# A graph and expert kernel: one pass moved from VectorE to ScalarE, one Exp moved forward, and a DMA transpose replaced by TensorE transposes

## The chip, the cores and the metric

The kernel runs on one core of a Trainium2 chip. The metric is the device time of one execution in microseconds, lower is better. All times below are of that one core.

## The reference

A node matrix x (6250 x 768, float32) goes through two residual blocks:

```python
x = x + gnn(layernorm(x), W1, b1, W2, b2, edge_index)   # two GCN convolutions, relu between them
x = x + soft_moe(layernorm(x), phi, scale, w1, b1, w2, b2)

# gnn, twice: h = x @ W ; out = segment_sum(h[src] * dinv[src] * dinv[dst], dst) + b   (100,000 edges + self loops)
# soft_moe:
xn, phin = l2norm(x), scale * l2norm(phi)
logits = xn @ phin                                # 6250 x (32 experts x 32 slots = 1024)
d_w = softmax(logits) over the 32 slots of one expert
c_w = softmax(logits) over all 1024 slots
slots = d_w.T @ xn                                # 1024 x 768
eo = gelu(slots_e @ w1_e + b1_e) @ w2_e + b2_e    # per expert
out = c_w @ eo                                    # 6250 x 768
```

## The kernel before

The 6250 rows are cut into 49 blocks of 128. A float32 value is carried as two float16 halves, a high one (the rounded value) and a low one (the value less the high half), and a product of two such values is three float16 matmuls (high-high, high-low, low-high). So every operand is made by one pass that writes the high half and another that needs the high half and writes the low one. Each engine has its own instruction stream in the order in which it is written, and they meet at semaphores. The stages run one after another, with a barrier between them:

- `first_layer` (tiles `a_...`, lines 814 to 1025): for each of 49 bins, GpSimd gathers 17 sets of 128 rows by indirect DMA into `ring`; TensorE adds them up with a selection matrix (`steps`, L995), transposes the result v (`turn(v2)`, L983), multiplies by W1 (`product`, L976), transposes h (`turn(h2)`, L983) and multiplies by W2 (L976). TensorE's order in one round is: product with W2 of bin i-2, steps 0 to 4, transposes of v, steps 5 to 8, product with W1, steps 9 to 13, transposes of h, steps 14 to 16. Between the product with W1 and the transposes of h, VectorE makes `u` (product times a factor plus bias, L961), ScalarE makes the high half of h with a Relu of `u` (L905), VectorE makes relu(u) in float32 into `tmp` (L963) and then the low half from `tmp` and the high half (L966).
- `second_layer` (tiles `m_...`, lines 1028 to 1385): the same gathering and selection (L1329), then layernorm, transposes of the high half (L1373) and of the low half (L1381) of xn through one PSUM tile `ps_t`, the logits (L1357), both softmaxes, and the sum of d_w.T @ xn over all bins in six units a bin (L1344), which VectorE adds into `slots` (`add`, L1217). On TensorE the six units lie between steps: steps 0-1, unit 0, 2-4, unit 1, 5-7, unit 2, transposes of high, 8-10, unit 3, transposes of low, 11-13, unit 4, 14-16, unit 5. A unit may only start when VectorE has added the unit two before it, since there are two PSUM buffers. ScalarE's order in one round includes: Exp for the 32-wise softmax (L1182), copy of the high transposes out of PSUM into `xT` (L1186), Exp for the 1024-wise softmax with its sum (L1189), cast of d_w (L1193). The low transposes wait for the copy L1186, as they reuse `ps_t`.
- `experts` (tiles `e_...`): the 32 experts' two small matmuls, fed by weight loads.
- `combine` (tiles `c_...`, lines 1526 to 1626): `eo` is split into halves `eh` and `el` (L1586, L1597). For each of the 49 blocks, SyncE's queue reads the block of c_w (128 x 2048 float16, both halves) with a DMA that transposes it (L1566) into `cT`, and reads the block of x (L1568); TensorE does 48 matmuls (L1623); VectorE scales the product and adds x (L1607); SyncE stores it (L1573). `cT`, `xb`, `ob` and the PSUM tile have two buffers each.

The `wait(engine, semaphore, value)` helper waits only when the value is above zero; `rounds` runs the first and last rounds unrolled and the rest in a loop.

Of the kernel before, what the change touches and what calls it, by code (L numbers as in the profile page):

```python
# [6 lines left out]
F16 = mybir.dt.float16  # L7
# [5 lines left out]
P = 128  # L13
# [83 lines left out]
def gnn_ffn(nc, x, src, dst, W1, b1, W2, b2, phi, scale, w1, eb1, w2, eb2, out):  # L97
    src_pad = nc.dram_tensor("src_pad", (QC * P, P), I32).ap()
    dst_pad = nc.dram_tensor("dst_pad", (QC * P, P), I32).ap()
    tab_dram = nc.dram_tensor("tab_dram", (QC * P, 4), I32).ap()  # L100
    table1 = nc.dram_tensor("table1", (NBR * P, 2 * D), F16).ap()
    table2 = nc.dram_tensor("table2", (NBR * P, 2 * D), F16).ap()
    x_pad = nc.dram_tensor("x_pad", (NBR * P, D), F32).ap()
    x2_dram = nc.dram_tensor("x2_dram", (NBR * P, D), F32).ap()
    cw_dram = nc.dram_tensor("cw_dram", (NBR * P, 2 * K), F16).ap()

    with ExitStack() as top:
        def sb(name, shape, dt):
            return top.enter_context(nc.sbuf_tensor(name, shape, dt))

        ident16 = sb("ident16", [P, P], F16)
        valid = sb("valid", [P, NB], F32)
        iota_x = sb("iota_x", [P, P, CW], F16)
        dloc = sb("dloc", [P, NT + CW - CT], F16)
        idx = sb("idx", [P, NT], I32)
        tab = sb("tab", [1, 4 * NBR], I32)
        dinv = sb("dinv", [P, NBR], F32)
        dinv_as = sb("dinv_as", [P, NBR], F32)
        dinv_s2 = sb("dinv_s2", [P, NBR], F32)
        dinv_g = sb("dinv_g", [P, NBR], F32)  # L120
        lnf = sb("lnf", [P, NBR], F32)
        lnb = sb("lnb", [P, NBR], F32)
        with ExitStack() as early:
            xs = early.enter_context(nc.sbuf_tensor("xs", [P, NBR, D], F32))
            prepare(nc, x, src, dst, src_pad, dst_pad, tab_dram, x_pad, xs, dloc, idx, tab, dinv, dinv_as,
                    lnf, lnb, valid, ident16, iota_x)
            first_table(nc, xs, lnf, lnb, table1)
        slots = sb("slots", [P, DC, K], F32)
        with ExitStack() as mid:
            phi_h = mid.enter_context(nc.sbuf_tensor("phi_h", [P, DC, K], F16))  # L130
            phi_l = mid.enter_context(nc.sbuf_tensor("phi_l", [P, DC, K], F16))
            brow2 = mid.enter_context(nc.sbuf_tensor("brow2", [P, D], F32))
            scl = mid.enter_context(nc.sbuf_tensor("scl", [P, 1], F32))
            with ExitStack() as conv:
                def sbc(name, shape, dt):
                    return conv.enter_context(nc.sbuf_tensor(name, shape, dt))

                W1s = (sbc("W1h", [P, DC, D], F16), sbc("W1l", [P, DC, D], F16))
                W2s = (sbc("W2h", [P, DC, D], F16), sbc("W2l", [P, DC, D], F16))
                brow1 = sbc("brow1", [P, D], F32)  # L140
                inv1 = sbc("inv1", [P, 1], F32)
                out2 = sbc("out2", [P, 1], F32)
                constants(nc, W1, b1, W2, b2, phi, scale, W1s, W2s, brow1, brow2, inv1, out2, dinv, dinv_s2, dinv_g,
                          phi_h, phi_l, scl)
                first_layer(nc, table1, table2, W1s, W2s, brow1, inv1, out2, idx, dloc, tab, dinv_as, dinv_s2, ident16, iota_x)
            second_layer(nc, table2, idx, dloc, tab, dinv_g, brow2, valid, phi_h, phi_l, scl, slots, ident16, iota_x,
                         x_pad, x2_dram, cw_dram)
        with ExitStack() as late:
            eo = late.enter_context(nc.sbuf_tensor("eo", [P, KC, D], F32))
            experts(nc, w1, eb1, w2, eb2, slots, eo, ident16)  # L150
            combine(nc, eo, cw_dram, x2_dram, out)


def prepare(nc, x, src, dst, src_pad, dst_pad, tab_dram, x_pad, acc, dloc, idx, tab, dinv, dinv_as,
# [657 lines left out]
def first_layer(nc, table, table2, W1s, W2s, brow, inv, out2, idx, dloc, tab, dinv_as, dinv_s2, ident16, iota_x):  # L812

    with ExitStack() as ctx:
# [35 lines left out]
        with nc.Block() as block:  # L850
# [25 lines left out]
            def _(act):  # L876
# [6 lines left out]
                for i in range(NBR + 1):  # L883
# [15 lines left out]
                    if i < NBR:  # L899
                        act.wait_ge(v_turned, i + 1)  # L900
                        wait(act, prod2, i)
                        nc.scalar.activation(vT[:, 0, :], ps_t[:, 0, 0:D], ACT.Copy).then_inc(vt_hi, 1)
                        act.wait_ge(biased, i + 1)
                        wait(act, h_turned, i)
                        nc.scalar.activation(h2[:, 0, :], u[:, :], ACT.Relu, scale=dinv_s2[:, bass.ds(b, 1)]).then_inc(h_hi, 1)  # L905
                        act.wait_ge(h_turned, i + 1)
                        act.wait_ge(prod1, i + 1)
                        nc.scalar.activation(vT[:, 0, :], ps_t[:, 0, 0:D], ACT.Copy).then_inc(ht_hi, 1)  # L908

            @block.vector  # L910
            def _(v):
# [20 lines left out]
                for i in range(NBR + 1):  # L932
# [22 lines left out]
                    if i < NBR:  # L955
# [3 lines left out]
                        v.wait_ge(prod1, i + 1)  # L959
                        wait(v, h_lo, i)  # L960
                        v.scalar_tensor_tensor(u[:, :], ps_o[:, 0:D], inv[:, 0:1], brow[:, :], ALU.mult, ALU.add).then_inc(biased, 1)  # L961
                        v.wait_ge(biased, i + 1)
                        v.tensor_scalar(tmp[:, :], u[:, :], dinv_s2[:, bass.ds(b, 1)], 0.0, ALU.mult, ALU.max).then_inc(h_f, 1)  # L963
                        v.wait_ge(h_f, i + 1)
                        v.wait_ge(h_hi, i + 1)
                        v.tensor_tensor(h2[:, 1, :], tmp[:, :], h2[:, 0, :], ALU.subtract).then_inc(h_lo, 1)  # L966
                        v.wait_ge(h_turned, i + 1)
                        v.tensor_copy(vT[:, 1, :], ps_t[:, 1, 0:D]).then_inc(ht_lo, 1)

# [61 lines left out]
def second_layer(nc, table, idx, dloc, tab, dinv_g, brow, valid, phi_h, phi_l, scl, slots, ident16, iota_x, x_pad, x2_dram, cw_dram):  # L1031

    with ExitStack() as ctx:
# [85 lines left out]
        with nc.Block() as block:  # L1119
# [35 lines left out]
            def _(act):  # L1155
# [5 lines left out]
                for i in range(1, NBR + 2):  # L1161
# [18 lines left out]
                    if 0 <= k < NBR:  # L1180
                        act.wait_ge(shifted, k + 1)
                        nc.scalar.activation(dwf[:, :], dwf[:, :], ACT.Exp).then_inc(expd, 1)  # L1182
                    if 0 <= j < NBR:
                        act.wait_ge(hi_turned, j + 1)
                        wait(act, logits, j)
                        nc.scalar.activation(xT[:, 0, :], ps_t[:, 0:D], ACT.Copy).then_inc(xt_hi, 1)  # L1186
                    if 0 <= k < NBR:
                        act.wait_ge(maxed, k + 1)
                        nc.scalar.activation(lg[:, :], lg[:, :], ACT.Exp, bias=nM[:, 0:1], accum_out=Z[:, 0:1]).then_inc(cexp, 1)  # L1189
                    if 0 <= k < NBR:  # L1190
                        act.wait_ge(dwf_r, k + 1)
                        wait(act, unit_r, dw_free(k))
# [332 lines left out]
                rounds(pe, n, body, head=2)  # L1525


def combine(nc, eo, cw_dram, x2_dram, out):

    with ExitStack() as ctx:  # L1530
        sems = phase_semaphores(nc, ctx)
# [5 lines left out]
        def sb(name, shape, dt):  # L1537
# [6 lines left out]
        am = sb("am", [P, 1], F32)  # L1544
        pw = sb("pw", [P, 1], F32)
        sc = sb("sc", [P, 1], F32)
        cT = sb("cT", [P, 2, 2 * KC, P], F16)
        xb = sb("xb", [P, 2, D], F32)
        ob = sb("ob", [P, 2, D], F32)
        ps_o = ctx.enter_context(nc.psum_tensor("c_po", [P, 2, 1024], F32))  # L1550
        maxed, allmax, scaled, e_hi, e_lo, dve, prod, summed = (sem("c_" + n) for n in (
            "maxed", "allmax", "scaled", "e_hi", "e_lo", "dve", "prod", "summed"))
        turned_in = [sem("c_cw0"), sem("c_cw1")]
        x_in = [sem("c_x0"), sem("c_x1")]
        stored = [sem("c_st0"), sem("c_st1")]
        n = (NBR + 1) // 2
# [1 line left out]
        with nc.Block() as block:  # L1558
            @block.sync
            def _(sp):  # L1560
                def body(j):
                    for s in range(2):
                        i = 2 * j + s
                        if exists(i, NBR):
                            wait(sp, prod, i - 1)
                            sp.dma_start(cT[:, s], cw_dram[bass.ds(i * P, P), :], transpose=True).then_inc(turned_in[s], 16)  # L1566
                            wait(sp, summed, i - 1)
                            sp.dma_start(xb[:, s, :], x2_dram[bass.ds(i * P, P), :]).then_inc(x_in[s], 16)  # L1568
                        b = i - 2
# [14 lines left out]
            def _(act):  # L1584
                act.wait_ge(scaled, 1)
                nc.scalar.activation(eh[:, :, :], eo[:, :, :], ACT.Copy, scale=sc[:, 0:1]).then_inc(e_hi, 1)  # L1586

            @block.vector
            def _(v):
                link = Chain(v, dve)  # L1590
# [9 lines left out]
                def body(j):  # L1600
                    for s in range(2):
                        i = 2 * j + s
                        if exists(i, NBR):
                            v.wait_ge(prod, i + 1)
                            v.wait_ge(x_in[s], 16 * (j + 1))
                            wait(v, stored[s], 16 * j)
                            v.scalar_tensor_tensor(ob[:, s, :], ps_o[:, s, 0:D], inv[:, 0:1], xb[:, s, :], ALU.mult, ALU.add).then_inc(summed, 1)  # L1607
                rounds(v, n, body, head=2)

            @block.tensor  # L1610
            def _(pe):
                pe.wait_ge(e_lo, 1)

                def body(j):
                    for s in range(2):
                        i = 2 * j + s
                        if exists(i, NBR):
                            pe.wait_ge(turned_in[s], 16 * (j + 1))
                            wait(pe, summed, i - 1)
                            for c in range(KC):  # L1620
                                for half, ee in ((0, eh), (0, el), (1, eh)):
                                    for a, e in ((0, 512), (512, D)):
                                        mm = nc.tensor.matmul(ps_o[:, s, a:e], cT[:, s, half * KC + c, :], ee[:, c, a:e],  # L1623
                                                              start=(c == 0 and half == 0 and ee is eh), stop=(c == KC - 1 and half == 1))
                            mm.then_inc(prod, 1)
                rounds(pe, n, body, head=2)
# [23 lines left out]
```

## Time and profile before

| | |
|---|---|
| median of 3 runs | 3674.74 us (3669.5 to 3676.86) |
| profiled execution | 3674.74 us, its span 3673.0 us |
| TensorE (PE) busy | 3161.0 us, 86% of the span |
| PE weight loads (PEld) busy | 1984.8 us, 54% |
| VectorE (DVE) busy | 1980.4 us, 54% |
| ScalarE (ACT) busy | 1148.7 us, 31% |
| GpSimd (POOL) busy | 1820.6 us, 50% |
| mean granted TensorE clock | 0.949 of full |
| DMA | 994.08 MB, mean 271 GB/s |

The span is the time from the first to the last instruction of the profiled execution; its own time has 1.7 us more around it. Busy shares are means over stages with different limits. PE is TensorE's matmuls, PEld its weight loads, which overlap them; a busy PE is not PE at its peak, since matmuls are pipelined. The first layer runs from about 349 to 1570 us of the span, the second from 1584 to 3008, the experts to 3257, the combine from 3258 to the end.

### The profile page before, as it was taken

Reading aid. Unit: us, or ns where it says so; the run is one execution under the profiler, and the core shown is the slowest. Engines: PE = TensorE matmul, PEld = TensorE weight load, DVE = VectorE, ACT = ScalarE, POOL = GpSimd, SP = SyncE. Lnnn points to the kernel's source line nnn. Section 1 sums busy time; section 2 is a strip of 40 time slices with the busy share of each in tenths; the row PEclk is TensorE's granted clock in tenths of the full one; section 3 lists DMA queues with packets and bytes.
Section 4 is the critical chain, followed back from the end, with each engine's and each line's share of the span. In section 5 each row is a group of like instructions: output and inputs, shape, how many; then the busy total and the mean of one; then the engine's idle time right before and its main releaser. Section 6 shows DMA issues by size and latency. Waiting matters only on the chain. (4 is left out here: it accounts for less than half of the span.)

```text
span 3673.0 us, 60606 instructions
## 1 busy us (share of the span) xinstructions
PE 3161.0 (86%) x19503; PEld 1984.8 (54%) x19503; DVE 1980.4 (54%) x3024; ACT 1148.7 (31%) x1365; POOL 1820.6 (50%) x1692
## 2 busy tenths in 40 slices
PE   7203999999999999969999999999999964459998
PEld 6202666666666666635555555555555521126665
DVE  8685444444444444438787878787878750021111
ACT  2753222222222222224444444444444420000000
POOL 0102777777777777467666666666666500000000
PEclk9956999999999999989999999999999987779999
DMA  8264999989998998579888888888888729946665
GB/s 339 109 236 146 315 326 316 309 304 309 311 309 305 308 311 308 191 275 340 294 301 301 299 295 301 298 299 299 301 302 295 278 88 361 352 146 170 170 166 143
DMA packets 360318, 994.08 MB, mean 271 GB/s; under 512 B 139442, under 2 KB 168396, under 8 KB 360064
## 3 DMA queue, kind: packets, MB, share of 16 engines
q0 software_dynamic: 133728, 656.12, 52.2%
q1 hardware_dynamic: 226336, 334.56, 26.8%
q8 instruction: 160, 2.62, 0.3%
q14 instruction: 94, 0.77, 0.1%
HBM read 841.95 MB, written 122.89 MB: 263 GB/s over the span
## 5 line engine op out<-in xcount | busy, mean ns | idle before, releaser
L1151 POOL DMA_INDIRECT m_ring<-table,idx x833 | 919.1, 1103 | 488.2 <-PE m_part L1329 237.5
L872 POOL DMA_INDIRECT a_ring<-table,idx x833 | 886.0, 1064 | 345.5 <-issue 179.2
L1329 PE MATMUL m_part<-m_ring,m_pick 128*128 128x512 f16 (+1 forms) x3332 | 601.4, 330 | 28.9 <-DMA m_ring<-table,idx 24.4
L995 PE MATMUL a_part<-a_ring,a_pick 128*128 128x512 f16 (+1 forms) x3332 | 582.4, 329 | 47.5 <-DMA a_ring<-table,idx 43.4
L1329 PEld LDWEIGHTS m_part<-m_ring,m_pick 128*128 128x128 f16 x3332 | 422.5, 142 | 177.4 <-issue 43.5
L995 PEld LDWEIGHTS a_part<-a_ring,a_pick 128*128 128x128 f16 x3332 | 414.9, 142 | 176.4 <-issue 57.4
L1344 PE MATMUL m_ps_s<-m_dw,m_xn 128*128 128x512 f16 x1764 | 429.0, 380 | 40.4 <-DVE slots L1217 39.5
L1623 PE MATMUL c_po<-c_eh,c_cT 128*128 128x512 f16 (+1 forms) x1568 | 320.1, 327 | 22.2 <-DVE c_el L1597 22.2
L1357 PE MATMUL m_ps_l<-phi_h,m_xT 128*128 128x512 f16 x1176 | 309.8, 379 | 0.0
L1344 PEld LDWEIGHTS m_ps_s<-m_dw,m_xn 128*128 128x128 f16 x1764 | 167.2, 98 | 225.7 <-issue 67.1
L976 PE MATMUL a_ps_o<-W2h,a_vT 128*128 128x512 f16 (+1 forms) x1176 | 248.3, 327 | 0.9 <-ACT a_vT L908 0.9
L976 PE MATMUL a_ps_o<-W1h,a_vT 128*128 128x512 f16 (+1 forms) x1176 | 247.1, 326 | 2.0 <-DVE a_vT L958 2.0
L1607 DVE SCALAR_TENSOR_TENSOR c_ob<-c_po,c_inv,c_xb 128x768 f32<-128x768 f32 x49 | 49.8, 1017 | 335.2 <-PE c_po L1623 335.2
L961 DVE SCALAR_TENSOR_TENSOR a_u<-a_ps_o,inv,brow 128x768 f32<-128x768 f32 x49 | 49.9, 1018 | 329.9 <-PE a_ps_o L976 329.9
L1217 DVE TENSOR_TENSOR slots<-slots,m_ps_s 128x512 f32<-128x512 f32 x288 | 196.6, 684 | 53.4 <-PE m_ps_s L1344 53.3
L1623 PEld LDWEIGHTS c_po<-c_eh,c_cT 128*128 128x128 f16 x1568 | 153.7, 98 | 124.6 <-DVE c_el L1597 22.7
L1157 ACT ACTIVATE m_part<-m_zeros 128x1536 f32<-128x1536 f32 x50 | 72.7, 1453 | 387.6 <-DVE m_acc L1248 379.3
L1623 PE MATMUL c_po<-c_el,c_cT 128*128 128x512 f16 (+1 forms) x784 | 192.2, 327 | 0.0
L1357 PEld LDWEIGHTS m_ps_l<-phi_h,m_xT 128*128 128x128 f16 x1176 | 114.9, 98 | 138.6 <-issue 0.3
L905 ACT ACTIVATE a_h<-a_u,dinv_s 128x768 f16<-128x768 f32 x49 | 45.9, 937 | 430.4 <-DVE a_u L961 430.4
L1357 PE MATMUL m_ps_l<-phi_l,m_xT 128*128 128x512 f16 x588 | 174.9, 379 | 0.0
L1581 POOL PARTITION_ALL_REDUCE c_am<-c_mx x1 | 0.4, 373 | 335.6 <-DVE c_mx L1591 335.6
(346 smaller groups left out, 4227.5 us busy)
## 6 DMA issues: line engine op xcount, KB each, us to landing
e_w1s<-in_L_ffn_w_dram SPq DMA_DIRECT2D x32, 1152.0 KB, 15.2
e_w2s<-in_L_ffn_w_dram SPq DMA_DIRECT2D x32, 1152.0 KB, 13.9
cw_dram<-m_cst SPq DMA_DIRECT2D x49, 512.0 KB, 5.9
x_pad<-xs SPq DMA_DIRECT2D x7, 2688.0 KB, 24.0
table<-stage SPq DMA_DIRECT2D x49, 384.0 KB, 2.3
a_own<-table SPq DMA_DIRECT2D x49, 384.0 KB, 6.1
table<-a_stage SPq DMA_DIRECT2D x49, 384.0 KB, 4.3
m_own<-table SPq DMA_DIRECT2D x49, 384.0 KB, 6.1
```

Of the source, the lines that this page charges most:

```text
L872: pool.indirect_dma_start(out=ring[:, t, :], out_offset=None, in_=table, in_offset=bass.IndirectOffsetOnAxis(ap=idx[:, k:k + 1], axis=0)). ...
L961: v.scalar_tensor_tensor(u[:, :], ps_o[:, 0:D], inv[:, 0:1], brow[:, :], ALU.mult, ALU.add).then_inc(biased, 1)
L976: mm = nc.tensor.matmul(ps_o[:, a:z], vT[:, half, c * P:(c + 1) * P], Wp[:, c, a:z], start=(c == 0 and half == 0 and Wp is Ws[0]), stop=(c ...
L995: mm = nc.tensor.matmul(part[:, bass.ds(to + a, z - a)], pick[:, i % 2, :, t], ring[:, t, half * D + a:half * D + z], start=False, stop=(t ...
L1151: pool.indirect_dma_start(out=ring[:, t, :], out_offset=None, in_=table, in_offset=bass.IndirectOffsetOnAxis(ap=idx[:, n:n + 1], axis=0)). ...
L1157: nc.scalar.activation(part[:, :], zeros[:, :].to_broadcast([P, 3 * 512]), ACT.Copy).then_inc(wiped, 1)
L1217: v.tensor_tensor(slots[:, c, a:a + 512], slots[:, c, a:a + 512], ps_s[:, unit % 2, :], ALU.add).then_inc(added, 1)
L1329: mm = nc.tensor.matmul(part[:, bass.ds(off + at, e - f)], pick[:, i % 2, :, t], ring[:, n % RING, half * D + f:half * D + e], start=False ...
L1344: mm = nc.tensor.matmul(ps_s[:, u % 2, :], xn[:, q % XN, xh, c * P:(c + 1) * P], dw[:, q % DW, dh, a:a + 512], start=(q == bins[0] and xh ...
L1357: mm = nc.tensor.matmul(ps_l[:, a:a + 512], xT[:, half, c * P:(c + 1) * P], ph[:, c, a:a + 512], start=(c == 0 and half == 0 and ph is phi ...
L1607: v.scalar_tensor_tensor(ob[:, s, :], ps_o[:, s, 0:D], inv[:, 0:1], xb[:, s, :], ALU.mult, ALU.add).then_inc(summed, 1)
L1623: mm = nc.tensor.matmul(ps_o[:, s, a:e], cT[:, s, half * KC + c, :], ee[:, c, a:e], start=(c == 0 and half == 0 and ee is eh), stop=(c == ...
```

## The change

Three edits, in three stages. In `first_layer`, relu(u) in float32 is made by ScalarE with a second Relu, in place in `u`, right behind the one that writes the high half; VectorE's own pass into `tmp` goes. In `second_layer`, ScalarE's Exp with the sum (L1189) moves ahead of the copy L1186. In `combine`, the block of c_w is read as it lies in DRAM, and TensorE transposes it in 16 pieces of 128 x 128 into a new PSUM tile; ScalarE copies the high half out of it, VectorE the low half. TensorE transposes block i ahead of the product of block i-1, and waits for `el` only ahead of the first product.

```diff
@@ first_layer, ScalarE
                         nc.scalar.activation(h2[:, 0, :], u[:, :], ACT.Relu, scale=dinv_s2[:, bass.ds(b, 1)]).then_inc(h_hi, 1)
+                        nc.scalar.activation(u[:, :], u[:, :], ACT.Relu, scale=dinv_s2[:, bass.ds(b, 1)]).then_inc(h_f, 1)
                         act.wait_ge(h_turned, i + 1)
@@ first_layer, VectorE
-                        v.wait_ge(biased, i + 1)
-                        v.tensor_scalar(tmp[:, :], u[:, :], dinv_s2[:, bass.ds(b, 1)], 0.0, ALU.mult, ALU.max).then_inc(h_f, 1)
+                        v.wait_ge(h_hi, i + 1)
                         v.wait_ge(h_f, i + 1)
-                        v.wait_ge(h_hi, i + 1)
-                        v.tensor_tensor(h2[:, 1, :], tmp[:, :], h2[:, 0, :], ALU.subtract).then_inc(h_lo, 1)
+                        v.tensor_tensor(h2[:, 1, :], u[:, :], h2[:, 0, :], ALU.subtract).then_inc(h_lo, 1)
@@ second_layer, ScalarE
                         nc.scalar.activation(dwf[:, :], dwf[:, :], ACT.Exp).then_inc(expd, 1)
+                        act.wait_ge(maxed, k + 1)
+                        nc.scalar.activation(lg[:, :], lg[:, :], ACT.Exp, bias=nM[:, 0:1], accum_out=Z[:, 0:1]).then_inc(cexp, 1)
                     if 0 <= j < NBR:
                         act.wait_ge(hi_turned, j + 1)
                         wait(act, logits, j)
                         nc.scalar.activation(xT[:, 0, :], ps_t[:, 0:D], ACT.Copy).then_inc(xt_hi, 1)
-                    if 0 <= k < NBR:
-                        act.wait_ge(maxed, k + 1)
-                        nc.scalar.activation(lg[:, :], lg[:, :], ACT.Exp, bias=nM[:, 0:1], accum_out=Z[:, 0:1]).then_inc(cexp, 1)
@@ combine, SyncE
-                            wait(sp, prod, i - 1)
-                            sp.dma_start(cT[:, s], cw_dram[bass.ds(i * P, P), :], transpose=True).then_inc(turned_in[s], 16)
+                            wait(sp, turned, i - 1)
+                            sp.dma_start(cw[:, s, :], cw_dram[bass.ds(i * P, P), :]).then_inc(cw_in[s], 16)
@@ combine, ScalarE
+                            act.wait_ge(turned, i + 1)
+                            wait(act, prod, i - 1)
+                            nc.scalar.activation(cT[:, s, 0, :], ps_t[:, s, 0, :], ACT.Copy).then_inc(hi_back, 1)
@@ combine, VectorE
-                            v.wait_ge(prod, i + 1)
-                            v.wait_ge(x_in[s], 16 * (j + 1))
-                            wait(v, stored[s], 16 * j)
-                            v.scalar_tensor_tensor(ob[:, s, :], ps_o[:, s, 0:D], inv[:, 0:1], xb[:, s, :], ALU.mult, ALU.add).then_inc(summed, 1)
+                            v.wait_ge(turned, i + 1)
+                            wait(v, prod, i - 1)
+                            v.tensor_copy(cT[:, s, 1, :], ps_t[:, s, 1, :]).then_inc(lo_back, 1)
+                        b = i - 1
+                        if exists(b, NBR):
+                            v.wait_ge(prod, b + 1)
+                            v.wait_ge(x_in[1 - s], 16 * (j + s))
+                            wait(v, stored[1 - s], 16 * (j + s - 1))
+                            v.scalar_tensor_tensor(ob[:, 1 - s, :], ps_o[:, 1 - s, 0:D], inv[:, 0:1], xb[:, 1 - s, :], ALU.mult, ALU.add).then_inc(summed, 1)
@@ combine, TensorE
-                pe.wait_ge(e_lo, 1)
-                            pe.wait_ge(turned_in[s], 16 * (j + 1))
-                            wait(pe, summed, i - 1)
+                            pe.wait_ge(cw_in[s], 16 * (j + 1))
+                            wait(pe, hi_back, i - 1)
+                            wait(pe, lo_back, i - 1)
+                            for half in range(2):
+                                for c in range(KC):
+                                    mm = nc.tensor.transpose(ps_t[:, s, half, c * P:(c + 1) * P], cw[:, s, half * K + c * P:half * K + (c + 1) * P], ident16[:, :])
+                            mm.then_inc(turned, 1)
+                        b = i - 1
+                        if exists(b, NBR):
+                            pe.wait_ge(hi_back, b + 1)
+                            pe.wait_ge(lo_back, b + 1)
+                            pe.wait_ge(e_lo, 1)
+                            wait(pe, summed, b - 1)
                             for c in range(KC):
...
```

## Rows read from the trace of the kernel before

**Rows 1.** Busy time by engine, granted clock and DMA share in three stretches, one a stage.

```profile
core 0: us, PE busy (x) PEld busy (x) DVE busy (x) ACT busy (x) POOL busy (x), PEclk, DMA share, GB/s
349.00:1570.00 1221.00, 1200.70 (x8036) 827.44 (x8036) 515.85 (x583) 327.44 (x391) 878.79 (x831) 0.99 0.87 300
1584.00:3008.00 1424.00, 1364.11 (x7448) 799.59 (x7448) 1112.13 (x1961) 627.83 (x682) 911.42 (x830) 0.99 0.83 288
...
3286.00:3663.00 377.00, 376.34 (x2316) 226.42 (x2314) 49.45 (x49) 0.00 (x0) 0.00 (x0) 1.00 0.61 165
```

**Rows 2.** The chain that ended last: start us, us, what.

```profile
3278.38 383.98 PE c_po L1623 x2352
```

**Rows 3.** First layer, the timeline of one bin: start us, us, engine, line, operands.

```profile
999.30 1.02 DVE L961 SCALAR_TENSOR_TENSOR a_u<-a_ps_o,inv,brow 128x768 f32<-128x768 f32 x1 [6.63 <-PE a_ps_o L976]
...
1000.44 0.94 ACT L905 ACTIVATE a_h<-a_u,dinv_s 128x768 f16<-128x768 f32 x1 [8.79 <-DVE a_u L961]
1000.45 0.62 DVE L963 TENSOR_SCALAR a_tmp<-a_u,dinv_s 128x768 f32<-128x768 f32 x1
...
1001.48 0.96 DVE L966 TENSOR_TENSOR a_h<-a_tmp,a_h 128x768 f16<-128x768 f32 x1 [0.41 <-ACT a_h L905]
...
1002.56 0.68 PEld L983 LDWEIGHTS a_ps_t<-ident,a_h 128*128 128x128 f16 x12 [0.39 <-issue]
```

**Rows 4.** Groups by line: weight loads of both first-layer transposes, busy, mean, idle before.

```profile
L983 PEld LDWEIGHTS a_ps_t<-ident,a_v 128*128 128x128 f16 x588 | 36.9, 98 | 4.2 <-issue 0.2
L983 PEld LDWEIGHTS a_ps_t<-ident,a_h 128*128 128x128 f16 x588 | 34.1, 98 | 23.0 <-issue 23.0
```

**Rows 5.** Timeline, second layer: two activations back to back on ACT.

```profile
2310.79 1.03 ACT L1178 ACTIVATE m_xn<-m_xb,m_xc,m_xf 128x768 f16<-128x768 f32 x1 [3.38 <-DVE m_xc L1274]
...
2311.72 1.01 ACT L1179 ACTIVATE m_tmp<-m_xb,m_xc,m_xf 128x768 f32<-128x768 f32 x1
```

**Rows 6.** Second layer, the timeline of one bin around the moved Exp.

```profile
2316.31 1.06 ACT L1182 ACTIVATE m_dwf<-m_dwf 128x1024 f32<-128x1024 f32 x1 [2.28 <-DVE m_dwf L1285]
...
2317.28 0.79 ACT L1186 ACTIVATE m_xT<-m_ps_t 128x768 f16<-128x768 f16 x1
...
2317.97 1.14 ACT L1189 ACTIVATE m_lg<-m_lg,m_nM 128x1024 f32<-128x1024 f32 x1
2318.18 0.45 PEld L1381 LDWEIGHTS m_ps_t<-ident,m_xn 128*128 128x128 f16 x6 [0.20 <-issue]
...
2318.61 1.83 PEld L1329 LDWEIGHTS m_part<-m_ring,m_pick 128*128 128x128 f16 x12
...
2319.01 0.19 ACT L1189 ACTIVATION_READ_ACCUMULATOR m_lg<-m_lg,m_nM 128x1 f32 x1
...
2320.67 0.69 DVE L1217 TENSOR_TENSOR slots<-slots,m_ps_s 128x512 f32<-128x512 f32 x1
...
2321.47 0.99 PEld L1344 LDWEIGHTS m_ps_s<-m_dw,m_xn 128*128 128x128 f16 x6 [1.03 <-issue]
...
2326.24 0.69 DVE L1217 TENSOR_TENSOR slots<-slots,m_ps_s 128x512 f32<-128x512 f32 x1 [0.90 <-PE m_ps_s L1344]
```

**Rows 7.** Timeline of PEld, an early bin of the second layer.

```profile
1649.22 0.35 PEld L1381 LDWEIGHTS m_ps_t<-ident,m_xn 128*128 128x128 f16 x6 [3.03 <-issue]
```

**Rows 8.** Windows, second layer: a stretch behind that idle time.

```profile
1650.00:1653.50 3.50, 3.50 (x14) 1.80 (x12) 3.02 (x7) 2.18 (x4) 2.89 (x3) 0.51 1.00 367
```

**Rows 9.** First layer, the timeline of PE at the transposes of v.

```profile
1014.31 0.83 PE L983 MATMUL a_ps_t<-ident,a_v 128*128 128x128 f16 x12
...
1014.98 2.77 PE L995 MATMUL a_part<-a_ring,a_pick 128*128 128x512 f16 x16
```

**Rows 10.** Groups by line: a VectorE copy out of PSUM.

```profile
L968 DVE COPY a_vT<-a_ps_t 128x768 f16<-128x768 f16 x49 | 27.3, 558 | 50.3 <-PE a_ps_t L983 50.3
```

**Rows 11.** DMA issues: KB each, median us from issue to landing.

```profile
c_xb<-x_dram SPq DMA_DIRECT2D x49, 384.0 KB, 4.0
```

**Rows 12.** Timeline of the DMA queue of SP in the combine.

```profile
3641.33 0.44 SPq L1568 DMA_DIRECT2D c_xb<-x_dram  x1
```

More of the change, by code:

```diff
@@ L150, in gnn_ffn @@
             experts(nc, w1, eb1, w2, eb2, slots, eo, ident16)
-            combine(nc, eo, cw_dram, x2_dram, out)
+            combine(nc, eo, cw_dram, x2_dram, ident16, out)
 def prepare(nc, x, src, dst, src_pad, dst_pad, tab_dram, x_pad, acc, dloc, idx, tab, dinv, dinv_as,
@@ L1525, in _, with combine @@
                 rounds(pe, n, body, head=2)
-def combine(nc, eo, cw_dram, x2_dram, out):
+def combine(nc, eo, cw_dram, x2_dram, ident16, out):
     with ExitStack() as ctx:
@@ L1546, in combine @@
         sc = sb("sc", [P, 1], F32)
-        cT = sb("cT", [P, 2, 2 * KC, P], F16)
+        cw = sb("cw", [P, 2, 2 * K], F16)
+        cT = sb("cT", [P, 2, 2, K], F16)
         xb = sb("xb", [P, 2, D], F32)
         ob = sb("ob", [P, 2, D], F32)
+        ps_t = ctx.enter_context(nc.psum_tensor("c_pt", [P, 2, 2, 1024], F16))
         ps_o = ctx.enter_context(nc.psum_tensor("c_po", [P, 2, 1024], F32))
-        maxed, allmax, scaled, e_hi, e_lo, dve, prod, summed = (sem("c_" + n) for n in (
-            "maxed", "allmax", "scaled", "e_hi", "e_lo", "dve", "prod", "summed"))
-        turned_in = [sem("c_cw0"), sem("c_cw1")]
+        maxed, allmax, scaled, e_hi, e_lo, dve, turned, hi_back, lo_back, prod, summed = (sem("c_" + n) for n in (
+            "maxed", "allmax", "scaled", "e_hi", "e_lo", "dve", "turned", "hi_back", "lo_back", "prod", "summed"))
+        cw_in = [sem("c_cw0"), sem("c_cw1")]
         x_in = [sem("c_x0"), sem("c_x1")]
@@ L1586, in _, with body @@
                 nc.scalar.activation(eh[:, :, :], eo[:, :, :], ACT.Copy, scale=sc[:, 0:1]).then_inc(e_hi, 1)
+                def body(j):
+                    for s in range(2):
+                        i = 2 * j + s
+                        if exists(i, NBR):
+                            act.wait_ge(turned, i + 1)
+                            wait(act, prod, i - 1)
+                            nc.scalar.activation(cT[:, s, 0, :], ps_t[:, s, 0, :], ACT.Copy).then_inc(hi_back, 1)
+                rounds(act, n, body, head=2)
             @block.vector
@@ L1622, in body @@
                                     for a, e in ((0, 512), (512, D)):
-                                        mm = nc.tensor.matmul(ps_o[:, s, a:e], cT[:, s, half * KC + c, :], ee[:, c, a:e],
+                                        mm = nc.tensor.matmul(ps_o[:, 1 - s, a:e], cT[:, 1 - s, half, c * P:(c + 1) * P], ee[:, c, a:e],
                                                               start=(c == 0 and half == 0 and ee is eh), stop=(c == KC - 1 and half == 1))
```

## The prediction, made before the change was run

> **What bounds the kernel now.** The change touches three stages that run one after another, so I read each by itself: first the busy times of each stage, then the chain that ended last, then one bin or block of each stage in the timeline, and the groups by line to see how often a gap seen there repeats.
>
> In the first layer TensorE is busy 1200.7 of 1221 us, in the second layer 1364.1 of 1424 us, and in the combine 376.3 of 377 us, at a granted clock of 0.99 to 1.00 [rows 1]. The chain that ended last says the same of the combine: 383.98 us of product, back to back, 7.84 us a block [rows 2]. So work added to TensorE there lies on the path. In the two layers the question is whether TensorE already waits for what the change makes later, or has cover left.
>
> **First layer: the second Relu on ScalarE.** The reader should see in the timeline that the low half of h is already what TensorE waits for. `u` is ready at 1000.32, ScalarE's Relu ends at 1001.38, VectorE's own pass ends before that (1001.07), the subtraction runs 1001.48 to 1002.44, and the transposes of h start at 1002.56 after 0.39 us of idle weight loads [rows 3]. That is every bin: the idle time ahead of the transposes of h sums to 23.0 us over 49 bins, 0.47 each, against 4.2 us (0.09 each) ahead of the transposes of v, which wait for nothing [rows 4]. So the five steps that cover the making of h are used up, and the removed VectorE pass (0.62 us) bought nothing by going, as it lay under ScalarE's pass.
>
> Now the subtraction waits for two ScalarE passes in a row. The second ends later than the first by its own length less the overlap of two neighbours. Two activations of the same width show both: 1.03 us long, the next starts 0.93 later, so the overlap is 0.10 [rows 5]. The Relu takes 0.94 [rows 3]; the row with a float32 output is 0.02 shorter than the one with float16 [rows 5], so I take 0.93 - 0.10 = 0.83 us. Bounds: 0.69, the spacing from the 0.79 us copy to the next activation [rows 6], and 1.01, the longer of such passes with no overlap [rows 5]. With no cover left, each bin pays all of it: 49 x 0.83 = 40.7 us (34 to 49). Everything behind on TensorE's queue (steps 14 to 16, the product with W2, the next steps) shifts with it; no other engine can give it back, because they wait for TensorE.
>
> **Second layer: the Exp ahead of the copy.** In the timeline the first Exp ends at 2317.37, the copy runs 2317.28 to 2318.07, and the transposes of the low half start 0.11 later, at 2318.18 [rows 6]. The moved Exp and the read of its sum occupy ScalarE from 2317.97 to 2319.20, 1.23 us [rows 6]. With it in front, the copy ends 1.23 us later, and so do the low transposes: 2319.41. Part of this is covered. Unit 4 starts at 2321.47 after 1.03 us of idle, released by VectorE's add of 2320.67 to 2321.36, not by TensorE's own steps, which ended at 2318.61 + 1.83 = 2320.44 [rows 6]. In the changed order these steps end at 2321.67, and unit 4 can start about 0.08 later at 2321.75: 0.28 us later than now. Unit 5 and VectorE's last add follow; that add already waits 0.90 us for TensorE [rows 6] and opens VectorE's chain of the next round, so the delay isn't caught up. I take 0.30 us for 45 full bins, 13.5 us. In the first two bins with an Exp there is no unit to cover it: the low transposes wait 3.03 us for the same copy [rows 7], so both pay 1.23, 2.5 us. Sum 16 us. Bounds: 0, if VectorE's chain sets the round alone, and 48 x 1.23 = 59, if the idle time of unit 4 just moves along. I take the value near the low end since the timeline shows the cover. The earlier sum of the Exp helps nobody: its reader on VectorE is queued behind the scaling of d_w, which ends at about 2320.5, and the sum is there at 2319.20 already [rows 6].
>
> **Combine: TensorE transposes.** Removed: a transposing DMA per block, under the product of the block before; the product never waits for it [rows 2]. Added to TensorE: 16 transposes a block. Twelve of them in the first layer move the next step from 1014.31 to 1014.98, 0.056 us each [rows 9]. So 16 cost 0.89 us. Those of blocks 0 and 1 run before `el` is ready and are free; 47 are on the path: 41.9 us. Upper bound 0.072 each, from six on the low half (2318.18 to 2318.61) [rows 6]: 54 us. VectorE's copy of block 0 is queued behind the pass that makes `el`, and the first product waits for it: a copy of 768 columns takes 0.558 us [rows 10], so 1024 take 0.74, once. After that the copies (VectorE 0.74, ScalarE about 1.0) have a whole product of 7.8 us to hide in. Sum 42.6 us (40 to 55).
>
> SyncE's queue: the read of block i is now issued behind the round before it, which waits for the sum of block i-3. From the end of that product it is about 1.1 us (the sum), two other issues ahead and its own, 0.44 us each [rows 12] and as much again between them where the queue is slow, so 2.3 us. 384 KB land in 4.0 us [rows 11]; 512 KB in proportion 5.3. It is there at about 7.6 us, and TensorE asks for it at 0.89 + 7.84 = 8.7 us. I cost it at nothing, with 1.1 us of cover.
>
> The Trainium skill has a rule that speaks against this edit. "TensorE: Matmul & The Clock Gate", section "Part 4: PE-mode transpose", gives about 275 ns for a 128 x 128 transpose in a kernel, and says that such transposes do not count as activity for the clock. At 275 ns one after another 47 x 16 would be 207 us, an estimate from that page, and the total about 3940. The spacing of 0.056 us in the trace says that they overlap, so only the second half of the rule stays as a rival.
>
> **Sum.** 40.7 + 16 + 42.6 = 99.3 us, made against the profiled execution of 3674.74 us, which is also the median of the three runs: 3774 us.
>
> **Rivals.**
> - The read of c_w comes late. For: only 1.1 us of cover, three transfers issued together. Against: the DMA engines are at 0.61 in this stage with the transposing DMA [rows 1]. It decides above a landing of 6.4 us; each us beyond costs 47 us: one us late gives 3821.
> - The clock falls. An idle time of 3 us was followed by a stretch at half clock (0.51 over 3.5 us) [rows 7, 8], which costs 1.7 us of work; in 48 bins or blocks that is 82 us, 3856. By the skill's rule on transposes, above, the 0.89 us of them would bring it in the combine. Against: with 24 transposes a bin and gaps of 0.39 to 1.03 us the clock stays at 0.99 [rows 1, 3, 6]; the new gap is 1.2 us.
> - The second layer has no cover for the Exp: 59 in place of 16 us, 3817. Or all of it is covered: 3758. The add that releases unit 4 tells: it stands still or shifts.
> - Gathers, not TensorE, pace the first layer (DMA share 0.87 [rows 1]), and the Relu hides: 3733. Against: TensorE idles 20 of 1221 us, and the transposes of h show the same gap in every bin.
> - The other side, not slower: VectorE's chain alone paces the second layer, and the Exp, which now comes before the copy, takes itself out of that chain. The other two terms are 83 us, so it decides from 83 / 48 = 1.73 us a round on. If the Exp's 1.23 us and the 0.90 us for which the last add waits went, 2.1 us a round, the total would be 3674.7 + 83.3 - 102 = 3656. Against: TensorE idles only 60 us in the whole stage [rows 1], so its busy time would have to shrink too, and the sum of that Exp is ready 1.3 us before VectorE can use it.
>
> **How the numbers follow.** Chances: the forecast 0.70, its own range 3762 to 3792 (the terms at 34 to 49, 13 to 20 and 41 to 48); read late 0.10; clock 0.04; second layer uncovered 0.05, fully covered 0.05; Relu hidden 0.03; not slower 0.03. The range 3755 to 3812 holds the forecast, the covered case and a read late by up to 0.8 us, and leaves out about 0.2. A difference of 0.2% (7 us) is about what can be told from none. Every case but the last is slower by far more than that; I split its 0.03 into faster 0.02 and same 0.01, which leaves slower 0.97.
>
> **What would show it.** Right: in the first layer the idle time ahead of the transposes of h grows from 0.39 to about 1.2 us a bin and the stage by 41 us; in the second layer the low transposes start about 1.2 us later against the first Exp, the gap of unit 4 goes to nearly nothing, and the stage grows by 16 us; in the combine the blocks are 8.7 us apart, no DMA stands as a releaser of TensorE, and the clock stays at 1.00. Wrong would be a stage that keeps its length, a DMA named ahead of the combine's transposes, or a clock below 0.98 in any of the three.

## The result and the profile after

| | before | after |
|---|---|---|
| median, 4 runs each | 3672.16 us | 3761.78 us (3759.87 to 3762.38) |
| ratio, 95% interval | | 1.024 (1.0227 to 1.0252) |
| profiled execution | 3674.74 us | 3760.73 us, span 3759.0 us |
| PE busy | 3161.0 us | 3208.9 us |
| DVE busy | 1980.4 us | 1980.0 us |
| ACT busy | 1148.7 us | 1239.1 us |

The change makes the kernel 89.6 us slower; 99 were forecast. The medians stand 89.6 us apart, the profiled executions 86.0. These are the three stages again, as engine busy times, granted clock, DMA share and GB/s of a window each:

```profile
350.00:1610.00 1260.00, 1200.83 (x8036) 827.10 (x8034) 485.61 (x534) 367.38 (x440) 868.27 (x830) 0.99 0.84 290
1626.00:3052.00 1426.00, 1365.11 (x7448) 803.59 (x7447) 1112.47 (x1962) 627.81 (x682) 906.28 (x829) 0.99 0.83 288
3331.00:3748.00 417.00, 417.00 (x3061) 267.80 (x3060) 76.97 (x95) 48.13 (x47) 0.00 (x0) 1.00 0.45 148
```

The clock is the same as in [rows 1]. (Over the whole span its mean is 0.964, against 0.949 before; but executions of the kernel before have means from 0.947 to 0.964, and their times do not follow them.) In the first layer TensorE is busy as long as before, in a stage 40 us longer: the time went into waiting. In the combine it is busy throughout, in a stage 42 us longer: it went into work. Measured in the trace from the first instruction of a stage to its last, the first layer grew from 1219.5 to 1259.7 us, the second layer from 1423.7 to 1425.5, the combine (from the first pass over `eo` to the last sum) from 404.3 to 446.7, and the pauses between stages by about 1.

**First layer.** One bin in the timeline, to be held against [rows 3]:

```profile
1044.11 1.02 DVE L962 SCALAR_TENSOR_TENSOR a_u<-a_ps_o,inv,brow 128x768 f32<-128x768 f32 x1 [6.76 <-PE a_ps_o L975]
...
1045.26 0.94 ACT L905 ACTIVATE a_h<-a_u,dinv_s 128x768 f16<-128x768 f32 x1 [8.79 <-DVE a_u L962]
...
1046.10 0.92 ACT L906 ACTIVATE a_u<-a_u,dinv_s 128x768 f32<-128x768 f32 x1
...
1047.12 0.96 DVE L965 TENSOR_TENSOR a_h<-a_u,a_h 128x768 f16<-128x768 f32 x1 [1.99 <-ACT a_u L906]
...
1048.20 0.69 PEld L982 LDWEIGHTS a_ps_t<-ident,a_h 128*128 128x128 f16 x12 [1.22 <-issue]
```

The second Relu ends at 1047.02, the subtraction follows at 1047.12, and the transposes start after 1.22 us of idle time instead of 0.39. The spacing from the first Relu to the second is 0.84 us and the second is 0.92 long, as computed. In the groups by line the waits of v stay as in [rows 4] and those of h grow by 39.9 us, 0.81 a bin:

```profile
L982 PEld LDWEIGHTS a_ps_t<-ident,a_v 128*128 128x128 f16 x588 | 36.9, 98 | 4.3
L982 PEld LDWEIGHTS a_ps_t<-ident,a_h 128*128 128x128 f16 x588 | 34.1, 98 | 62.9 <-issue 62.9
```

**Second layer.** One bin, to be held against [rows 6]:

```profile
2357.59 1.06 ACT L1181 ACTIVATE m_dwf<-m_dwf 128x1024 f32<-128x1024 f32 x1 [2.28 <-DVE m_dwf L1283]
...
2358.55 1.13 ACT L1183 ACTIVATE m_lg<-m_lg,m_nM 128x1024 f32<-128x1024 f32 x1
...
2359.59 0.19 ACT L1183 ACTIVATION_READ_ACCUMULATOR m_lg<-m_lg,m_nM 128x1 f32 x1
2359.68 0.79 ACT L1187 ACTIVATE m_xT<-m_ps_t 128x768 f16<-128x768 f16 x1
...
2360.59 0.35 PEld L1379 LDWEIGHTS m_ps_t<-ident,m_xn 128*128 128x128 f16 x6 [1.33 <-issue]
...
2360.93 1.83 PEld L1327 LDWEIGHTS m_part<-m_ring,m_pick 128*128 128x128 f16 x12
...
2361.95 0.69 DVE L1215 TENSOR_TENSOR slots<-slots,m_ps_s 128x512 f32<-128x512 f32 x1
...
2362.83 1.07 PEld L1342 LDWEIGHTS m_ps_s<-m_dw,m_xn 128*128 128x128 f16 x6
```

The copy starts 2.09 us after the first Exp instead of 0.97, so 1.12 later, not 1.23: the read of the Exp's sum overlaps the next pass too. The low transposes start when it ends, now after 1.33 us of idle time. Their six weight loads take 0.34 us to the next step, 0.43 before. Unit 4 follows the steps with 0.07 us between, 0.88 us after the start of VectorE's add; it was 0.80. So of 1.12 us nearly all is covered and 0.08 comes out, where 0.28 was forecast. (1.33 us is the longest of these waits; the full bins have 0.6 to 1.33.) The early bins have no cover, as forecast: 4.12 us of idle time instead of the 3.03 of [rows 7]:

```profile
1690.50 0.56 PEld L1379 LDWEIGHTS m_ps_t<-ident,m_xn 128*128 128x128 f16 x6 [4.12 <-issue]
```

**Combine.** The chain that ended last, at its start (start us, us, what); [rows 2] had one piece here:

```profile
3321.75 0.70 DVE c_cT L1615
...
3322.54 9.37 PE c_po L1646 x48
3331.90 0.89 PE c_pt L1635 x16
3332.80 7.80 PE c_po L1646 x48
3340.59 0.89 PE c_pt L1635 x16
```

VectorE's copy of block 0 takes 0.70 us ahead of the first product; from block 2 on, 0.89 us of transposes stand between products of 7.80 us. The read of c_w does arrive in time: issued at 3629.97, 5.0 us from issue to landing (the last number of the second row, a median), asked for at 3636.01:

```profile
3629.97 0.33 SPq L1566 DMA_DIRECT2D c_cw<-cw_dram  x1
```

```profile
c_cw<-cw_dram SPq DMA_DIRECT2D x49, 512.0 KB, 5.0
```

```profile
3636.01 1.06 PE L1635 MATMUL c_pt<-ident,c_cw 128*128 128x128 f16 x16
```

### The profile page after: what moved, and what is told of

Read it like the earlier page. It is cut to its first block and busy times, and to the rows that moved or that the text cites. A ratio compares the mean times of both kernels' runs of the same rounds, so it can differ in the third digit from the quotient of the medians.

```text
span 3759.0 us, 62611 instructions
## 1 busy us (share of the span) xinstructions
PE 3208.9 (85%) x20287; PEld 2034.3 (54%) x20287; DVE 1980.0 (53%) x3024; ACT 1239.1 (33%) x1463; POOL 1806.4 (48%) x1692
## 5 line engine op out<-in xcount | busy, mean ns | idle before, releaser
L872 POOL DMA_INDIRECT a_ring<-table,idx x833 | 876.0, 1052 | 392.0 <-issue 177.4
L1646 PE MATMUL c_po<-c_eh,c_cT 128*128 128x512 f16 (+1 forms) x1568 | 327.7, 326 | 12.7 <-DVE c_cT L1615 12.7
L1594 ACT ACTIVATE c_cT<-c_pt 128x1024 f16<-128x1024 f16 x49 | 50.0, 1023 | 368.7 <-PE c_pt L1635 368.7
## 6 DMA issues: line engine op xcount, KB each, us to landing
e_w2s<-in_L_ffn_w_dram SPq DMA_DIRECT2D x32, 1152.0 KB, 11.3
```

The source lines that it names most:

```text
L872: pool.indirect_dma_start(out=ring[:, t, :], out_offset=None, in_=table, in_offset=bass.IndirectOffsetOnAxis(ap=idx[:, k:k + 1], axis=0)). ...
L1594: nc.scalar.activation(cT[:, s, 0, :], ps_t[:, s, 0, :], ACT.Copy).then_inc(hi_back, 1)
L1646: mm = nc.tensor.matmul(ps_o[:, 1 - s, a:e], cT[:, 1 - s, half, c * P:(c + 1) * P], ee[:, c, a:e], start=(c == 0 and half == 0 and ee is e ...
```

## The experiments

All times are medians against the kernel before on the same chip, whose median was 3671.71 us beside the first four runs, 3671.85 beside the larger dose and the three orders of steps run alone, and 3669.54 beside the last three; ratios have 95% intervals.

**The three edits, each alone.** Their diffs are the parts of the diff shown above, by stage.

First layer alone:

> The kernel before with only the second Relu moved to ScalarE. Theory (TensorE waits for the low half of h, nothing covers it): the idle time ahead of the transposes of h goes from 0.39 to 1.22 us in every bin, the first layer grows by 40 us, the total is 3712 to 3714. Rival (the three edits' costs interact, or the pause between the stages belongs to this edit): more than 2 us off that.

Second layer alone:

> The kernel before with only the Exp moved ahead of the copy. Theory from the trace of the changed kernel (the idle time of unit 4 covers it, and VectorE's register loads at the head of a round take the last tenth of a microsecond): the low transposes start 1.0 us later, the stage grows by 2 us, the total is 3674 to 3675. The recorded prediction's own term: 16 us, 3688. Rival (the first layer's longer bins hid it): more than 5 us.

Combine alone:

> The kernel before with only the combine changed. Theory: 47 blocks at 0.89 us plus the first copy: 42 to 43 us, 3714 to 3715, blocks 8.69 us apart, clock 1.00. Rival (the clock or the read of c_w costs part of it): a block spacing that isn't 7.80 + 0.89.

| kernel | median | before | ratio |
|---|---|---|---|
| Relu edit alone | 3710.87 | 3671.71 | 1.0104 (1.0089 to 1.0119) |
| Exp edit alone | 3680.04 | 3671.71 | 1.0021 (1.0012 to 1.0030) |
| combine alone | 3712.81 | 3671.71 | 1.0117 (1.0101 to 1.0132) |

39.2 + 8.3 + 41.1 = 88.6 us, against 89.6 for all three: the costs add, and the rival that the longer first layer hid part of the Exp falls. The Exp edit is the surprise. From the two profiled executions it was put at 2 us before this run; timed, it is 8, with an interval of 4 to 11. The reason is in the comparison, not in the kernel: the second layer's length varies between executions of the same code. First to last instruction of its steps and units, in the profiled executions whose second layer is unchanged, takes 1423.7 us (before), 1419.6 (Relu alone) and 1418.5 (combine alone); with the Exp moved it is 1425.5 (all three edits) and 1431.4 (Exp alone). Three later executions with an unchanged second layer lie between 1418.5 and 1423.7 as well. The execution of before that was profiled was on the long side of its own spread. So the pair of profiles can't size this edit, and the timed 8 us stands. A tenth of a microsecond in 45 bins and about 1 us in each of the two early ones make some 6 of it; what the other 2 are, within an interval of 4 to 11, no run shows.

**Relu with more cover.**

```diff
-                    steps(9, 14)
+                    steps(9, 15)
...
-                    steps(14, CT)
+                    steps(15, CT)
```

> As the Relu edit alone, but TensorE does six steps instead of five between the product with W1 and the transposes of h, and two instead of three behind them. Theory (the cost is missing cover): one step of 0.64 us more hides that much of it, the idle time falls from 1.22 to about 0.58 us, the total is 9 to 10 us above the kernel before instead of 40. Rival (ScalarE's extra pass costs its length wherever it lies): still 40 us above.

Measured 3679.66 us, 1.0021 (1.0012 to 1.0031), 8.0 us above. The waits of h in the Relu edit alone and then with the longer cover:

```profile
L982 PEld LDWEIGHTS a_ps_t<-ident,a_h 128*128 128x128 f16 x588 | 34.1, 98 | 63.0 <-issue 63.0
```

```profile
L982 PEld LDWEIGHTS a_ps_t<-ident,a_h 128*128 128x128 f16 x588 | 33.6, 97 | 31.8 <-issue 31.8
```

The extra pass costs what it sticks out, not what it lasts: one step of TensorE hides 31 of its 40 us. The rival falls.

**The same order of steps in the kernel before.**

> The kernel before with only the order of TensorE's steps in the first layer changed: six steps instead of five ahead of the transposes of h, two instead of three behind. Theory: the idle time of 0.39 us ahead of the transposes falls to its floor of 0.07, 49 x 0.32 = 16 us less, 3656. Rival (the gap moves behind the transposes, since the copy of h out of PSUM loses a step of cover): no change.

Measured 3658.93 us, 0.9964 (0.9950 to 0.9978): 12.9 us less, with the waits at 0.08 us but for the last bin. That is less than the 16 expected: the waits fall by 15.1 us, but the weight loads themselves now take 36.9 us instead of 34.1:

```profile
L983 PEld LDWEIGHTS a_ps_t<-ident,a_h 128*128 128x128 f16 x588 | 36.9, 98 | 7.9 <-issue 3.7
```

**Second layer: a larger dose.** Behind the moved Exp (L1189 in the numbering of before):

```diff
+                        nc.scalar.activation(idle[:, :], zeros[:, :].to_broadcast([P, D]), ACT.Copy)
```

> The Exp edit alone, and behind the moved Exp one more ScalarE pass of 768 columns that writes a tile nobody reads (it adds work and leaves the output as it is). It delays the copy out of PSUM by another 0.7 us. Theory (unit 4's idle time of 0.9 us was the cover and is used up, so anything more goes through): about 0.65 us in 45 bins more than the Exp edit alone, 29 to 35 us above it, some 40 us above the kernel before. Rival (VectorE's chain sets the round and takes this up as well): as the Exp edit alone, 8 us above the kernel before.

Measured 3699.20 us, 1.0075 (1.0059 to 1.0091): 27.4 us above before, 19 above the Exp edit alone. Neither expectation holds: more came through than the rival says, and only about 0.4 of 0.73 us a bin. The copy does start 0.73 us behind the start of the extra pass:

```profile
2361.77 0.83 ACT L1186 ACTIVATE m_idle<-m_zeros 128x768 f16<-128x768 f32 x1
...
2362.50 0.79 ACT L1190 ACTIVATE m_xT<-m_ps_t 128x768 f16<-128x768 f16 x1
```

The rest shows up as shorter idle time ahead of VectorE's first addition of a round, which stands behind two loads of registers. The groups by line, before, with the Exp edit and with the dose. The row of `m_tmp` has that idle time (the part named "issue", 45 rounds); the rows of `m_ps_s` and `m_ps_t` are TensorE's waits ahead of the units and of the low transposes, to which the next two experiments are compared:

```profile
L1344 PE MATMUL m_ps_s<-m_dw,m_xn 128*128 128x512 f16 x1764 | 429.0, 380 | 40.4 <-DVE slots L1217 39.5 <-DVE slots L1214 0.5
...
L1245 DVE TENSOR_TENSOR m_tmp<-m_part,m_base 128x512 f32<-128x512 f32 x98 | 50.1, 553 | 115.5 <-issue 82.8 <-PE m_part L1329 32.7
...
L1381 PE MATMUL m_ps_t<-ident,m_xn 128*128 128x128 f16 x294 | 24.8, 221 | 5.5 <-ACT m_xT L1186 5.5
```

```profile
L1343 PE MATMUL m_ps_s<-m_dw,m_xn 128*128 128x512 f16 x1764 | 431.3, 382 | 11.3 <-DVE slots L1216 11.0
...
L1244 DVE TENSOR_TENSOR m_tmp<-m_part,m_base 128x512 f32<-128x512 f32 x98 | 50.1, 553 | 114.7 <-issue 78.4 <-PE m_part L1328 36.3
...
L1380 PE MATMUL m_ps_t<-ident,m_xn 128*128 128x128 f16 x294 | 24.6, 220 | 38.5 <-ACT m_xT L1188 38.4
```

```profile
L1246 DVE TENSOR_TENSOR m_tmp<-m_part,m_base 128x512 f32<-128x512 f32 x98 | 50.1, 553 | 101.6 <-issue 64.6 <-PE m_part L1330 36.9
```

82.8, 78.4 and 64.6 us, so 1.84, 1.74 and 1.44 us a round. Between the Exp edit and the dose that is 14 us less, of the 33 that the dose should give, and 33 - 14 = 19 is what was measured. With the dose VectorE's last add comes 0.9 us later than before (its waits for the units sum to 92.6 us instead of 53.4), and one could think that a later add shortens the head of the next round. The next two runs speak against it: there the add waits less, and the head is shorter too. The difference between 82.8 and 78.4 tells nothing: executions with an unchanged second layer have 78.6 to 82.8. What sets the length of these loads stays open.

**Second layer: the steps laid otherwise.**

```diff
-                    steps(11, 14)
+                    steps(11, 16)
                     unit(4)
-                    steps(14, CT)
+                    steps(16, CT)
```

With 15 in place of 16:

> The kernel before with one step more ahead of unit 4 of the second layer (four and two instead of three and three). Theory: TensorE fills 0.64 of its 0.9 us of idle time, unit 5 and VectorE's last add come 0.6 us earlier, 45 x 0.6 = 27 us less, 3645. Rival (VectorE's own chain sets the round): no change.

As shown:

> As the run before with two steps more ahead of unit 4 (five and one). Theory: the idle time of unit 4 is filled, 0.85 to 0.9 us a bin less, at which point VectorE's last add no longer waits for TensorE: 38 to 40 us less, 3632. Rival: no more than one step gives, or no change.

Measured 3640.80 us, 0.9914 (0.9898 to 0.9930), and 3638.18 us, 0.9906 (0.9890 to 0.9921): 31 and 34 us less, where 27 and 38 to 40 were expected. So the idle time of unit 4 was real, with 0.75 us a bin gained, and the first step gives nearly all of it. TensorE's waits for `slots` fall from 40.4 us, above, to 12.9. VectorE's waits for the units fall from 53.4 to 30.9 us, and the idle time at the head of its round from 82.8 to 65.7 (70.5 with one step):

```profile
L1344 PE MATMUL m_ps_s<-m_dw,m_xn 128*128 128x512 f16 x1764 | 429.6, 381 | 12.9 <-DVE slots L1217 12.4
...
L1217 DVE TENSOR_TENSOR slots<-slots,m_ps_s 128x512 f32<-128x512 f32 x288 | 196.9, 685 | 30.9 <-PE m_ps_s L1344 30.7
...
L1245 DVE TENSOR_TENSOR m_tmp<-m_part,m_base 128x512 f32<-128x512 f32 x98 | 50.1, 554 | 98.9 <-issue 65.7 <-PE m_part L1329 33.2
...
L1381 PE MATMUL m_ps_t<-ident,m_xn 128*128 128x128 f16 x294 | 24.4, 219 | 5.1 <-ACT m_xT L1186 5.1
```

**The Exp edit on top of that.**

> The Exp edit together with five and one steps around unit 4. Theory (the Exp costs little only because unit 4's idle time was there to cover it; here that time is already spent, and the low transposes, all the steps behind them and both units lie on one chain with VectorE's round): the Exp costs some 34 us against the same order of steps without it, instead of 8: 3668 to 3678, as the Exp edit alone. Rival (the Exp costs 8 us wherever the steps lie): 3646.

Measured 3679.09 us, 1.0024 (1.0015 to 1.0034), 9.6 us above before where the order of steps without the Exp edit is 33.7 below. Taken from those two ratios, the Exp costs 43 us here (34 expected) and 8 there. It is the same wait for the copy, but nothing behind it is idle any more:

```profile
L1343 PE MATMUL m_ps_s<-m_dw,m_xn 128*128 128x512 f16 x1764 | 429.9, 381 | 11.5 <-DVE slots L1216 11.4
...
L1380 PE MATMUL m_ps_t<-ident,m_xn 128*128 128x128 f16 x294 | 24.7, 220 | 37.6 <-ACT m_xT L1188 37.6
```

The wait is counted best at the weight loads of the low transposes, which are the first of TensorE to stand still. Without and with the Exp edit, first in the order of steps of before, then with five and one:

```profile
L1381 PEld LDWEIGHTS m_ps_t<-ident,m_xn 128*128 128x128 f16 x294 | 20.7, 99 | 17.4 <-issue 10.5
```

```profile
L1380 PEld LDWEIGHTS m_ps_t<-ident,m_xn 128*128 128x128 f16 x294 | 17.5, 97 | 60.4 <-issue 60.1
```

```profile
L1381 PEld LDWEIGHTS m_ps_t<-ident,m_xn 128*128 128x128 f16 x294 | 20.4, 98 | 16.7 <-issue 9.5
```

```profile
L1380 PEld LDWEIGHTS m_ps_t<-ident,m_xn 128*128 128x128 f16 x294 | 17.6, 97 | 59.6 <-issue 59.1
```

This settles the size: the moved Exp adds 43 us to TensorE's waits in either order, 0.9 us a bin on average. In the order of before, most of it is given back ahead of the units: their matmuls wait 29 us less (40.4 to 11.3), their weight loads 39 us less (225.7 to 187.1), which leaves 4 to 14 for the 8 timed. With five and one there was little left to give back (12.9 to 11.5 and 187.8 to 185.2), and the 43 come out in full. Put the other way round: once the Exp is moved, the order of steps gives nothing, 3679 us against 3680.

**The read of c_w, twice.** In the changed combine alone:

```diff
+                            sp.dma_start(spare[:, s, :], cw_dram[bass.ds(i * P, P), :]).then_inc(spare_in[s], 16)
                             sp.dma_start(cw[:, s, :], cw_dram[bass.ds(i * P, P), :]).then_inc(cw_in[s], 16)
...
+                            pe.wait_ge(spare_in[s], 16 * (j + 1))
                             pe.wait_ge(cw_in[s], 16 * (j + 1))
```

> The changed combine alone, with every block of c_w read twice: first into a spare tile, then into the one that is transposed; TensorE waits for both. Theory (the read has about 1.0 us of cover: issued at 3615.12, landing after 4.7 to 5.0, asked for at 3621.17 in the run with the combine alone): a second 512 KB and a second issue make it land some 1.9 us later, so about 0.9 us too late in 47 blocks, 42 us above the changed combine alone (20 to 50). Rival (the DMA engines, at a share of 0.45, take it in at no cost): no change.

Measured 3747.39 us, 1.0211 (1.0194 to 1.0228): 78 us above before, some 37 above the changed combine alone. The sum is near the 42 expected, its form isn't: in all but the first blocks every second one waits, 0.9 to 2.3 us, and the ones between don't.

```profile
3627.15 1.05 PE L1641 MATMUL c_pt<-ident,c_cw 128*128 128x128 f16 x16 [1.12 <-DMA c_cw<-cw_dram]
...
3635.84 1.06 PE L1641 MATMUL c_pt<-ident,c_cw 128*128 128x128 f16 x16
...
3646.25 1.05 PE L1641 MATMUL c_pt<-ident,c_cw 128*128 128x128 f16 x16 [1.55 <-DMA c_cw<-cw_dram]
```

```profile
L1641 PE MATMUL c_pt<-ident,c_cw 128*128 128x128 f16 x784 | 53.3, 223 | 36.8 <-DMA c_cw<-cw_dram 36.2 <-issue 0.5
```

```profile
c_cw<-cw_dram SPq DMA_DIRECT2D x49, 512.0 KB, 6.2
```

Of the 36.8 us of waits, 8.9 lie in the first two blocks, ahead of the first product, where they cost nothing. The landing went from 5.0 to 6.2 us, behind a later issue. So the cover of the read was about a microsecond; a second read of the block uses it up in every other block.

**Both orders of steps in the kernel before.**

> The kernel before with both orders of TensorE's steps changed (six and two in the first layer, five and one around unit 4 in the second). Theory: the stages run one after another, so the two gains add: 13 + 34 = 47 us less, 3625. Rival (part of it is lost between the stages): less than 40.

Measured 3624.68 us against 3669.54, 0.9874 (0.9858 to 0.9891): 44.9 us less (47 expected), the fastest of all the kernels. It has none of the three edits.

## Why the prediction came out as it did

- **Relu.** Forecast 40.7 us, measured 39.2. Each step is in the trace: no cover left, one pass's length less the overlap, every bin the same, nothing given back.
- **Exp.** Forecast 16 us (0 to 59), measured 8. The mechanism held: the delay goes through TensorE's steps to unit 4, whose idle time covers most of it, and the early bins pay in full. The size of the term failed: 0.30 us a full bin, where the trace has 0.08. Two parts of it: the copy moved 1.12 us, not 1.23, as the read of the sum overlaps the next pass; and the transposes behind an idle TensorE take 0.09 us less to the next step. Whether VectorE's round then passes on the 0.08 in full, as the prediction took it, no run shows.
- **Combine.** Forecast 42.6 us, measured 41.1; 0.89 us a block and 0.70 for the first copy. The Trainium skill ("TensorE: Matmul & The Clock Gate", section "Part 4: PE-mode transpose") has such transposes not count for the clock; in the combine's window the clock is 1.00 with 16 of them in each 8.7 us. They stand between products that keep TensorE busy, so whether transposes by themselves would count no run here shows. The estimate of 207 us, from the 275 ns of the same section of the Trainium skill, did not come out either: 16 transposes take 0.89 us, 0.056 each, as in [rows 9].
- **The rivals.** The read came in time, with a cover near the 1.1 us of the forecast. The clock stayed. TensorE, not the gathers, paces the first layer. The rival of the other side fell too: the moved Exp took nothing out of VectorE's chain, and the Exp edit alone is slower.
- **The sum.** 99 forecast, 90 measured; the 8 us too many of the Exp's term are the larger part of the difference. No errors cancel: the other two terms were high as well, by 1.5 us each. In absolute time it is 3774 against 3762, as the kernel before also came out 2.6 us faster than the one execution from which the forecast started.

## What to carry to other kernels

The price of moving a pass to another engine is read at the place where its reader waits: count the idle time in front of that reader and the idle time further down the same queue, for the second can hide a delay as the first does. Where both are spent nearly the whole pass comes out, as the Exp shows with 8 us in one order of steps and 43 in another. And a wait that repeats in every bin is a hint to lay the work of the waiting engine otherwise: moving one step in the first layer and two in the second gave 45 us.

## What the runs showed of the hardware that was not expected

- The second layer's length differs by 5 us between profiled executions of the same code (1418.5 to 1423.7), so a difference of one pair of profiles below that says nothing.
- The read of ScalarE's accumulated sum (0.19 us) overlaps the next pass by 0.10, as a pass does.
- The idle time ahead of VectorE's first instruction behind two register loads is not constant: 82.8 us in all before, 64.6 when the instruction ahead of them came 0.9 us later, but also 65.7 and 70.5 where that instruction waited less than before. No run shows what sets it.
